# Second layer of a four-layer graph network: homes and order of the transposed probabilities

## What was changed

`pr_t` gets four pieces instead of two. For half 1, the transposes of pieces 0 and 1 move ahead of the next group's scores, and ScalarE copies these two ahead of its normalisation. In each half the transposes of pieces 2 and 3 stand between the two parts of the output projection, and the value products of all four pieces follow in one run. (The diff as it is, without its file header.)

```diff
@@ -121,7 +121,7 @@
         pr = sb("pr", [P, 2, PB, R, C, N])
         sums = sb("sums", [P, PB, R * C])
         rinv = sb("rinv", [P, PB, R * C])
-        pr_t = sb("pr_t", [P, 2, R, N])
+        pr_t = sb("pr_t", [P, PB * C, R, N])
         o_hi = sb("o_hi", [P, C, PB * N], F32R)
         o_lo = sb("o_lo", [P, C, PB * N], F32R)
 
@@ -354,42 +354,35 @@
                                           buf_b[hd, f, nodes(PB * half + b2)], start=True, stop=True)
                 m.then_inc(S("s_done"), 1)
 
+            def turn_p(half, p, j):
+
+                b2, f = divmod(j, C)
+                pe.wait_ge(S("prob_ready"), 2 * p + b2 + 1)
+                if j >= 2:
+                    pe.wait_ge(S("pt_ready"), 4 * p + j - 1)
+                for r in range(R):
+                    m = pe.transpose(ps[:, 4 + f, nodes(r)], pr[:, half, b2, r, f, :], ident[:])
+                m.then_inc(S("pt_done"), 1)
+
             def attend(half, p, project):
 
-
-                def turn_p(j):
+                if project:
+                    project_o(p - 1, 0)
+                turn_p(half, p, 2)
+                turn_p(half, p, 3)
+                if project:
+                    project_o(p - 1, 1)
+                pe.wait_ge(S("pt_ready"), 4 * p + 4)
+                if not (isinstance(p, int) and p == 0):
+                    pe.wait_ge(S("o_lo_ready"), p)
+                for j in range(PB * C):
                     b2, f = divmod(j, C)
-                    pe.wait_ge(S("prob_ready"), 2 * p + b2 + 1)
-                    if j >= 2:
-                        pe.wait_ge(S("pt_ready"), 4 * p + j - 1)
-                    for r in range(R):
-                        m = pe.transpose(ps[:, 4 + f, nodes(r)], pr[:, half, b2, r, f, :], ident[:])
-                    m.then_inc(S("pt_done"), 1)
-
-                def apply_p(j):
-                    b2, f = divmod(j, C)
-                    pe.wait_ge(S("pt_ready"), 4 * p + j + 1)
-                    if j == 0 and not (isinstance(p, int) and p == 0):
-                        pe.wait_ge(S("o_lo_ready"), p)
                     o = f * PB * N + b2 * N
                     for r in range(R):
                         v_cols = slice(f * P + r * HD, f * P + (r + 1) * HD)
                         m = pe.matmul(ps[r * HD:(r + 1) * HD, 6, o:o + N], vals[:, 0, 2 * half + b2, v_cols],
-                                      pr_t[:, j % 2, r, :], start=True, stop=True)
-                    return m
-
-                turn_p(0)
-                turn_p(1)
-                if project:
-                    project_o(p - 1, 0)
-                apply_p(0)
-                turn_p(2)
-                apply_p(1)
-                turn_p(3)
-                if project:
-                    project_o(p - 1, 1)
-                apply_p(2)
-                apply_p(3).then_inc(S("pv_done"), 1)
+                                      pr_t[:, j, r, :], start=True, stop=True)
+                m.then_inc(S("pv_done"), 1)
 
             def project_o(p, b2):
 
@@ -415,6 +408,9 @@
                 if first:
                     pe.wait_ge(S("fin0"), G)
                 project_qk(2, k1_hi, k1_lo, "k_done")
+                if not first:
+                    for j in range(C):
+                        turn_p(1, 2 * g - 1, j)
                 scores(g, 0)
                 if not first:
                     attend(1, 2 * g - 1, True)
@@ -427,6 +423,8 @@
                 pe.wait_ge(ht_ready, g + G + 2)
                 scores(g, 1)
                 pe.wait_ge(S("v1_ready"), g + 1)
+                for j in range(C):
+                    turn_p(0, 2 * g, j)
                 attend(0, 2 * g, not first)
 
             pe.wait_ge(su_lo, 1)
@@ -487,6 +485,8 @@
             pe.wait_ge(hi_ready, 2 * G + 1)
             pe.wait_ge(lo_ready, 2 * G + 1)
             project2(0, True, True)
+            for j in range(C):
+                turn_p(1, NP - 1, j)
             attend(1, NP - 1, True)
             sum_rows(0, True)
             for b2 in range(PB):
@@ -852,7 +852,7 @@
 
             def take_turned(p, j):
                 act.wait_ge(S("pt_done"), 4 * p + j + 1)
-                act.activation(flat(pr_t[:, j % 2]), ps[:, 4 + j % C, :], ACT.Copy).then_inc(S("pt_ready"), 1)
+                act.activation(flat(pr_t[:, j]), ps[:, 4 + j % C, :], ACT.Copy).then_inc(S("pt_ready"), 1)
 
             def exponent(p, half, b2):
                 act.wait_ge(S("shifted"), 2 * p + b2 + 1)
@@ -876,9 +876,12 @@
                     act.wait_ge(S("k_done"), C * g + f + 1)
                     act.activation(buf_b[:, f, :], ps[:, 2 + f, :], ACT.Identity, bias=bk_c[:, f:f + 1])\
                        .then_inc(S("k_ready"), 1)
+                if not first:
+                    for j in range(C):
+                        take_turned(2 * g - 1, j)
                 normalise(g + G + 1, nxt)
                 if not first:
-                    for j in range(PB * C):
+                    for j in range(C, PB * C):
                         take_turned(2 * g - 1, j)
                 if first:
                     h_part(g + G + 1, 0)
```

## The program it belongs to

```python
x = x + _L1_gnn_ref(jnp.maximum(_layernorm(x), 0.0), adj, Wq, bq, Wk, bk, Wv, bv, Wo, bo)

q = (x @ Wq + bq).reshape(b, n, H, HD)          # k, v in the same way
scores = jnp.einsum('bqhd,bkhd->bhqk', q, k) / jnp.sqrt(jnp.float32(HD))
scores = scores + (1.0 - adj)[None, None, :, :] * -1000000000.0
attn = jax.nn.softmax(scores, axis=-1)
out = jnp.einsum('bhqk,bkhd->bqhd', attn, v).reshape(b, n, d)
return out @ Wo + bo
```

## The kernel as it stood

| what | value |
|---|---|
| median of 3 runs | 854.42 us (851.6 to 857.23) |
| span of the profiled execution | 848.1 us (its own time is not listed apart from the runs) |
| TensorE busy | 758.9 us, 89% |
| GpSimd busy | 592.9 us, 70% |
| VectorE busy | 673.4 us, 79% |
| ScalarE busy | 522.9 us, 62% |
| mean granted TensorE clock | 0.973 |

### Its profile

How to read it: one execution, slowest core, us unless ns; L and a number is a source line. 1 busy time by engine, 2 the same in 40 slices (tenths; PEclk the granted TensorE clock), 3 DMA queues, 4 the chain that set the end, 5 groups by cost and what they waited for, 6 DMA issues and landing times.

```text
span 848.1 us, 18684 instructions
## 1 busy us (share of the span) xinstructions
PE 758.9 (89%) x6577; PEld 654.0 (77%) x6577; DVE 673.4 (79%) x1330; ACT 522.9 (62%) x806; POOL 592.9 (70%) x464
## 2 busy tenths in 40 slices
PE   5899999999699999999999999998877888878997
PEld 5888888888577777777777777776766777767997
DVE  4777767677888888888988888887788888888994
ACT  3644555444577767677676777676566666555562
POOL 2523232232599899988889998998488888779873
PEclk9999999999999999999999999999999999897999
DMA  6441000000000000000000000000000000001233
GB/s 213 150 142 31 0 0 0 0 0 0 2 2 0 0 0 0 1 0 0 0 0 0 0 0 0 0 0 0 1 1 0 0 0 0 0 1 50 100 124 124
DMA packets 20913, 19.95 MB, mean 24 GB/s; under 512 B 1696, under 2 KB 20768, under 8 KB 20896
## 3 DMA queue, kind: packets, MB, share of 16 engines
q1 hardware_dynamic: 20896, 19.73, 7.1%
HBM read 11.34 MB, written 8.39 MB: 23 GB/s over the span
## 4 chain that ended last, share of the span: by engine, by line
POOL 33%; issue 31%; DVE 17%; PE 12%; ACT 5%; POOLq 1%; DMA 0%; DVEq 0%; SPq 0%; ACTq 0%
POOL pr L1037 7%; PE ps L244 6%; POOL pr L1044 5%; POOL rstd L990 5%; POOL xs L1000 4%; POOL xs L1068 3%; DVE wstage L660 3%; DVE st L544 3%; DVE mx L665 3%; PE ps L511 3%; DVE sums L670 2%; POOL p L1072 2%; POOL e L1076 2%; ACT h_t L813 2%; ACT pr L860 2%
## 5 line engine op out<-in xcount | busy, mean ns | idle before, releaser
L1037 POOL TENSOR_TENSOR pr<-wstage,mx 128x1024 f32<-128x1024 f32 x64 | 121.5, 1898 | 28.5 <-DVE mx L665 28.5
L1044 POOL TENSOR_TENSOR pr<-pr,rinv 128x1024 f32<-128x1024 f32 x64 | 120.7, 1897 | 14.2 <-DVE rinv L675 14.2
L807 ACT ACTIVATE xn<-xs,nmr,rstd 128x256 f32 (+1 forms) x192 | 99.6, 592 | 23.3 <-POOL nmr L992 23.3
L660 DVE TENSOR_TENSOR wstage<-ps,maskb 128x1024 f32<-128x1024 f32 x64 | 78.0, 1219 | 35.4 <-PE ps L353 35.0
L855 ACT ACTIVATE pr_t<-ps 128x512 f32<-128x512 f32 x128 | 72.6, 592 | 45.5 <-PE ps L366 45.5
L860 ACT ACTIVATE pr<-pr 128x1024 f32<-128x1024 f32 x64 | 67.9, 1061 | 41.7 <-POOL pr L1037 41.6
L670 DVE TENSOR_REDUCE sums<-pr 128x8 f32<-128x1024 f32 x64 | 78.0, 1219 | 19.0 <-ACT pr L860 19.0
L544 DVE BATCH_NORM_STATS2 st<-xs 128x6 f32 (+1 forms) x256 | 89.3, 411 | 4.3 <-DMA xs<-in_x_dram 4.3
L366 PE MATMUL ps<-ident,pr 128*128 128x128 f32 x512 | 78.9, 288 | 8.1 <-POOL pr L1044 6.8
L665 DVE TENSOR_REDUCE mx<-wstage 128x8 f32<-128x1024 f32 x64 | 78.1, 1220 | 2.2
L1021 POOL TENSOR_TENSOR rnrm<-nrm,expo 128x4 f32<-128x4 f32 x16 | 31.6, 1973 | 65.2 <-DVE nrm L625 65.2
(11 more groups left out here) (162 smaller groups left out, 2190.1 us busy)
## 6 DMA issues: line engine op xcount, KB each, us to landing
xs<-in_x_dram SPq DMA_DIRECT2D x16, 512.0 KB, 3.5
out_dram<-xs SPq DMA_DIRECT2D x15, 512.0 KB, 2.9
out_dram<-xs SPq DMA_DIRECT2D x2, 256.0 KB, 2.2
wq<-in_L_gnn_Wq_dram SPq DMA_DIRECT2D x1, 256.0 KB, 3.7
wk<-in_L_gnn_Wk_dram SPq DMA_DIRECT2D x1, 256.0 KB, 3.8
wv<-in_L_gnn_Wv_dram SPq DMA_DIRECT2D x1, 256.0 KB, 4.0
w_o<-in_L_gnn_Wo_dram SPq DMA_DIRECT2D x1, 256.0 KB, 5.2
wstage<-in_L_gnn_Wq_dram SPq DMA_DIRECT2D x1, 256.0 KB, 5.4
```

The costliest lines, as they stand in the source:

```text
L660: dve.tensor_tensor(sc[:, b2], ps[:, 0:R, b2 * C * N:(b2 + 1) * C * N].rearrange("p r (f n) -> p r f n", f=C), maskb[:].unsqueeze(1).unsqu ...
L807: i = act.activation(xn[:, b, :], xg(g, b, 1), ACT.Identity, bias=nmr[:, 0, b:b + 1], scale=rstd[:, 0, b:b + 1])
L1037: pool.tensor_tensor(pr[:, half, b2].rearrange("p r f n -> p (r f) n"), sc[:, b2].rearrange("p r f n -> p (r f) n"), bcol(mx[:, b2, :], N) ...
L1044: pool.tensor_tensor(t, t, bcol(rinv[:, b2, :], N), ALU.mult).then_inc(S("prob_ready"), 1)
```

## Timing with the edit

Run time went up by 1.6%.

| | before | after |
|---|---|---|
| median | 855.73 us, 4 runs (the three above and a fourth; 851.6 to 857.23) | 868.23 us, 4 runs (864.11 to 869.13) |
| ratio | 1 | 1.0156, 95% interval 1.0115 to 1.0197 |
| profiled execution | span 848.1 us | 868.67 us, span 866.5 us |
| PE, DVE, ACT, POOL busy, us | 758.9, 673.4, 522.9, 592.9 | 750.0, 675.0, 520.0, 593.0 |
| second layer, us a group | 23.30 | 24.22 |

The kernel became slower by 12.5 us. The busy times hardly moved, and TensorE's fell: the lost time is waiting. The last row of the table is taken between the starts of VectorE's first mask (line 660, which adds the mask to the scores) of the second and of the last group, 14 groups apart: 239.42 to 565.60 us before, 241.09 to 580.10 us after. That is 326.18 and 339.01 us, 12.83 us apart.

What follows compares the result with a forecast made beforehand. The prediction took a ring across engines to bound the second layer: 1.09 us of transposes, less a little key wait and 0.15 us, left about 0.9 us a group, 13.5 us over fifteen, forecast 867.5 us, range 861 to 872.

Steps and rivals of the forecast that it cites:

- a ring across engines: Second layer: TensorE's scores, VectorE's mask and maximum, GpSimd's subtraction and later steps bound it; mask waits 35.0 us over 15 groups.
- the transposes start about when the scores could run without a break: Ahead of the scores: needing the first scaled probabilities, eight transposes start near 377.95 us, scores could run unbroken at 378.03.
- 0.9 us a group is left of the 1.09 us: Scores in each second-layer group: 1.09 us of transposes, less a little hidden key wait and 0.15 us, leaves about 0.9.
- the wait for keys that they hide: TensorE ahead of the scores: transposes cover a little of the key wait, so scores end near 380.2, not 379.2.
- what GpSimd's queue was to hide: GpSimd's first subtraction follows its own queue by a narrow margin, so 0.15 us a group was taken off the delay.
- fifteen groups give 13.5 us: Second layer: about 0.9 us kept in each of fifteen groups adds 13.5 us.
- the one run of value products counts as nothing: TensorE after the scores: fewer switches between transposes and products save some tenths of a microsecond a half, counted as nothing.
- a slack at GpSimd: GpSimd's queue might absorb the scores' delay, a condition for the alternative end at 851.4 us.
- the other side: Second layer: delay absorbed, uninterrupted products pull later work forward 0.2 us a group, 851.4 us; chance of over 1% faster 0.05.

## Afterwards

### Why the prediction was right

The forecast was 867.5 us (861 to 872) and the measured median 868.23 us, against 855.73 before.

The main cause: the eight early transposes stand in TensorE's program ahead of the next group's scores and need probabilities that GpSimd scales only just before the scores could run to their end. With that move alone the kernel took 866.71 us (ratio 1.0134, 1.0096 to 1.0173) and 24.21 us a group in the second layer; the whole change has 24.22 and the kernel before 23.30. With everything but that move it took 854.74 us and 23.31 us a group.

Below, the mask is VectorE's addition of the mask to a group's first scores, and the scaling pair is GpSimd's scaling of the probabilities of the half before, from whose start the times are counted.

- **That a ring across engines sets the second layer's pace, and the mask waits for the scores at one place of it.** Right. The idle time ahead of the mask went from 2.35 to 3.29 us a group, 0.94 us, and the group from 23.30 to 24.22 us. From a mask to the next scaling pair it is 19.92 us before and 19.91 after; only the stretch from the pair to the mask grew, from 3.38 to 4.32 us. TensorE's own busy time over the run fell, from 758.9 to 750.0 us.
- **That the transposes start about when the scores could run without a break.** Right, and it is what decides. The first scaled probabilities let them start 1.95 us after the scaling pair began; the scores' last stretch had started 2.09 us after it. A wait for those probabilities with no transposes behind it cost 0.06 us a group, and eight transposes that wait for nobody cost 0.05 us. Only both together cost 0.92: TensorE sits idle for 0.66 us until the probabilities come, and the 1.09 us of transposes then fall into the time of the scores.
- **That 0.9 us a group is left of the 1.09 us.** The sum came out right, but not one of its terms. The prediction let the scores end 1.0 us later (the transposes, less a little for the wait for keys that they hide), and that was nearly so: the transposes start 0.14 us ahead of where the scores' last stretch had started, the scores follow 1.02 us behind the transposes' start, and from the scores' start to the mask it is 1.35 us in place of 1.29, which makes the mask 0.94 us later. Then 0.15 us was taken off for what GpSimd's queue was to hide. It hid nothing: GpSimd's first subtraction came 2.66 us after the mask's start before and 2.65 after, and from the mask's start to the second graph's exponential it is 6.93 us in both traces. Without that term the prediction's own working gives 1.0 us a group, so that it hit 0.92 so closely is in part luck.
- **That fifteen groups give 13.5 us.** Between the masks of 15 groups the trace shows 12.83 us over 14 intervals, 0.92 each; fifteen would be 13.7. The medians differ by 12.5 us, and the interval of the ratio, taken of 855.73 us, runs from 9.8 to 16.9 us. Added to the 854.42 us then known, 13.5 us give 867.9 and not 867.5; no reason is given for the difference. That the forecast lies within 0.7 us of the median is luck too, as the four runs of the kernel before spread over 5.6 us.
- **That the one run of value products counts as nothing.** Right. It shortened the products of a half from 1.50 us (0.43 + 0.43 + 0.64) to 1.08, and TensorE's wait for the mask ahead of the next query projection grew from 0.63 to 0.89 us. With the four homes and the one run of products but without the early transposes the ratio was 1.0 (0.9981 to 1.0019).
- **That the uninterrupted products and a slack at GpSimd might carry the time to the other side, 851.4 us.** Neither happened: the products alone left the time where it was, and the slack did not exist.

### What to carry to other kernels

Before moving work ahead on an in-order engine, find out when its operands arrive, not only where the engine is idle: an idle gap is free only for work that can start when the gap begins. Here eight transposes of data that was already there fitted between the key projection and the scores, a gap of about a microsecond, for 0.05 us a group; the real ones, whose data came at the end of that gap, cost 0.92 us. And saved engine time is worth only what the wait ahead of the next shared step leaves of it: the value products of a half took 0.42 us less, TensorE's wait ahead of the next query projection grew by 0.26 us, and the group stayed at 23.31 us, against 23.30 before.

### What the runs showed of the hardware

Transposes of 128x128 f32 in a row pass far quicker than their mean duration says. The profile's row for them after the change gives 284 ns for one, while eight of them take 1.09 us in the timeline, 0.136 us each; eight times the mean would have been 2.27 us:

```profile
L364 PE MATMUL ps<-ident,pr 128*128 128x128 f32 x512 | 71.2, 284 | 31.4 <-POOL pr L1047 31.4
```

The Trainium skill, "TensorE: Matmul & The Clock Gate", Part 4: PE-mode transpose, gives about 275 ns for a bf16 transpose within a kernel. The mean of the row here, 284 ns for f32, is near that; eight in a row took 0.136 us each. The granted clock in the stretch from 260 to 560 us was 1.00 before and after, the higher of the two levels (2.4 GHz).
